# Half the memory for POOL's transfer descriptors in a two-layer graph network

## What was changed

```diff
-    nc = _bacc.Bacc("TRN2", target_bir_lowering=False, num_devices=1)
+    nc = _bacc.Bacc("TRN2", target_bir_lowering=False, num_devices=1, dynamic_dma_scratch_size=8192)
```

## What the kernel has to compute

```python
# layer 0, with h = relu(layernorm(x)); inputs = h, 8 relations, 4 heads of 64
feat_all = jnp.einsum('ni,rhid->rnhd', inputs, conv_weights)
feat_src_e = feat_all[edge_type, edge_src]
feat_dst_e = feat_all[edge_type, edge_dst]
el = jnp.sum(feat_src_e * attn_l[edge_type], axis=-1)
er = jnp.sum(feat_dst_e * attn_r[edge_type], axis=-1)
e = jax.nn.leaky_relu(el + er, negative_slope=LEAKY_SLOPE)
m = jax.ops.segment_max(e, edge_dst, num_segments=N_NODES)
ex = jnp.exp(e - m[edge_dst])
denom = jax.ops.segment_sum(ex, edge_dst, num_segments=N_NODES)
alpha = ex / denom[edge_dst]
h = jax.ops.segment_sum(alpha[..., None] * feat_src_e, edge_dst, num_segments=N_NODES)
h = h.reshape(N_NODES, OUT_FEAT) + h_bias
# x = x + h; layer 1, with node_feats = relu(layernorm(x))
W = jnp.einsum('rb,bio->rio', comp, basis)
h_all = jnp.einsum('ni,rio->nro', node_feats, W)
msgs = h_all[src, edge_types]
agg = jax.ops.segment_sum(msgs, dst, num_segments=node_feats.shape[0])
rgcn_out = agg + node_feats @ loop_w + h_bias
h = jax.nn.gelu(rgcn_out + node_feats, approximate=False)
# layernorm of h with gamma and beta, and x = x + that
```

## Baseline

| | |
|---|---|
| time, median of 3 runs | 3606.76 us (3606.55 to 3608.61) |
| time of the profiled execution | 3613.38 us |
| its span in the profile | 3611.7 us |
| TensorE, matmuls | 2074.0 us busy, 57% of the span |
| POOL | 2014.6 us busy, 56% |
| VectorE | 1536.2 us busy, 43% |
| mean granted TensorE clock | 0.702 |

### Profiler output for the unedited kernel

How to read it: one execution, slowest core, us unless ns; L and a number is a source line. 1 busy time by engine, 2 the same in 40 slices (tenths; PEclk the granted TensorE clock), 3 DMA queues, 4 the chain that set the end, 5 groups by cost and what they waited for, 6 DMA issues and landing times.

```text
span 3611.7 us, 26416 instructions
## 1 busy us (share of the span) xinstructions
PE 2074.0 (57%) x8092; PEld 1432.8 (40%) x8092; DVE 1536.2 (43%) x3220; ACT 664.0 (18%) x1202; POOL 2014.6 (56%) x2138
## 2 busy tenths in 40 slices
PE   7873565756566666657575766344445444445445
PEld 6762343434344343434343443133324233333324
DVE  6663464545454554554454543122323222323324
ACT  4423222222222222323222211000000000000001
POOL 6636554454545454554545433666666666766664
PEclk9985666767777676767676778566657666666657
DMA  7355433343434343434343324333333333333332
GB/s 229 146 201 151 114 104 102 113 120 104 127 105 123 103 125 104 124 105 124 101 124 103 111 69 134 90 93 93 98 92 99 100 93 93 102 93 96 97 92 71
DMA packets 168507, 403.13 MB, mean 112 GB/s; under 512 B 49742, under 2 KB 75821, under 8 KB 160683
## 3 DMA queue, kind: packets, MB, share of 16 engines
q0 software_dynamic: 95312, 261.58, 26.2%
q1 hardware_dynamic: 73050, 139.85, 11.1%
HBM read 325.41 MB, written 75.86 MB: 111 GB/s over the span
## 4 chain that ended last, share of the span: by engine, by line
another core or an unknown queue 35%; PE 30%; DVE 21%; issue 9%; ACT 2%; DVEq 2%; POOL 1%; DMA 0%; ACTq 0%; SPq 0%; POOLq 0%
PE PB L1837 16%; DVE ACC L1321 5%; DVE Z L1349 5%; PE PB L1948 4%; PE PB L1789 3%; PE PB L1912 3%; DVE OHZ L1531 2%; DVE ERM L1330 1%; ACT L1597 1%; DVEq L1297 1%; PE PB L1953 1%; POOL Z L834 1%; DVE OHZ L1339 1%; PE PB L1951 1%
## 5 line engine op out<-in xcount | busy, mean ns | idle before, releaser
L834 POOL DMA_INDIRECT Z<-tab,KI x1963 | 1859.0, 947 | 1431.9 <-PE PB L1837 640.9
L1837 PE MATMUL PB<-Z,OHZ 128*128 128x260 f32 (+1 forms) x3926 | 1270.7, 470 | 1136.2 <-issue 836.2
L1837 PEld LDWEIGHTS PB<-Z,OHZ 128*128 128x128 f32 x3926 | 874.2, 232 | 1457.2 <-issue 1033.1
L1321 DVE TENSOR_TENSOR ACC<-ACC,PB 128x260 f32 (+1 forms) x997 | 421.8, 423 | 1701.3 <-remote 1314.4
L1349 DVE TENSOR_TENSOR Z<-Z,PB 128x2048 f32<-128x2048 f32 (+1 forms) x125 | 284.1, 2273 | 0.1
L1948 PE MATMUL PB<-w,ht 128*128 128x512 f32 x480 | 259.6, 702 | 1.8 <-ACT ht L1707 1.8
L1896 PE MATMUL PB<-OHZ,ERG 128*32 128x256 bf16 x1494 | 120.8, 345 | 146.1 <-issue 135.6
L1912 PE MATMUL PB<-pick,ERM 128*128 128x16 f32 (+1 forms) x504 | 113.3, 375 | 135.4 <-DVE ERM L1330 135.4
L1681 ACT ACTIVATE ERG<-ER 128x96 bf16 x498 | 89.6, 267 | 546.2 <-PE PB L1896 527.8
L1769 ACT ACTIVATE ACC<-ACC 128x256 f32<-128x256 f32 x30 | 10.4, 406 | 905.1 <-DVE ACC L1321 820.5
L1912 PEld LDWEIGHTS PB<-pick,ERM 128*128 128x128 f32 (+1 forms) x504 | 109.9, 330 | 157.9 <-DVE ERM L1330 157.9
(11 more groups left out here) (333 smaller groups left out, 1493.9 us busy)
## 6 DMA issues: line engine op xcount, KB each, us to landing
OHZ<-dlt SPq DMA_DIRECT2D x31, 1024.0 KB
Z<-tab,KI POOLq DMA_INDIRECT x1963
tab<-st SPq DMA_DIRECT2D x120, 256.0 KB
tab<-Z SPq DMA_DIRECT2D x24, 1040.0 KB, 4.3
TD<-typ SPq DMA_DIRECT2D x31, 256.0 KB
tab<-Z SPq DMA_DIRECT2D x5, 1024.0 KB, 7.4
xn<-xb SPq DMA_DIRECT2D x30, 128.0 KB, 1.7
X<-xn SPq DMA_DIRECT2D x6, 640.0 KB
```

The costliest lines, as they stand in the source:

```text
L834: pool.indirect_dma_start(to, None, tab, at).then_inc(d_fe[g % 2][part(g, k) * layer], 16)
L1321: dv.tensor_tensor(a, a, bank(done + i)[:, 0:width], ALU.add).wait_op(*previous, "sem-ge").then_inc(*o.of(s_add))
L1837: last = pe.matmul(p, OH[:, slot, k + i, :], rows_, start=(i == 0), stop=(i == n - 1))
```

## Expected

Layer 1 was taken as bounded by a loop of POOL and TensorE, layer 0 more by TensorE. The sum was 3606.8 us plus nothing for the change, giving 3607 us, with a range of 3600 to 3618 us.

## On the chip

New time over old: 1.0019, so close to no change.

The kernel with 8,192 bytes took 3613.51 us in the median of 20 runs (3608.23 to 3618.53), and the kernel before 3607.04 us in 20 runs made beside them (3600.61 to 3610.96). The ratio is 1.0019, with a 95% interval of 1.0012 to 1.0026: slower by 6.5 us, a small difference and a clear one. It lies within 0.2%, if only just, and the interval reaches past that.

A forecast was written before the change was run, and what follows sets the result against it.

The forecast's parts named there:

- The forecast of no change beyond 0.2%: Whole kernel: 3607 us predicted; chance 0.81 of within 0.2%, 0.06 of faster and 0.13 of slower by more.
- the term put at nothing: Whole kernel: the change's own cost, added to 3606.8 us as nothing, since it neither removes nor adds work.
- It can cost time only if POOL finds the memory full, or pays at its end: POOL's descriptor writing: the only two ways to lose time, neither seen; gathers take 940 ns at least, 946 in the median.
- The queue drains four times as fast as it is filled, so the memory won't run full: Gather queue: its transfers keep the 16 engines busy 26.2% of the span, so only a few gathers should be outstanding.
- Layer 1 is bounded by a loop in which POOL issues a gather every 1.25 us and pauses for TensorE: Layer 1: 0.95 us busy plus 0.30 us of issue per gather, with pauses until TensorE frees part of Z.
- The pauses 32 gathers apart come from the kernel's own waits: POOL's long pauses: they come a group of 32 gathers apart and are explained by the kernel's waits for TensorE.
- The rival, that the 35 waits with an unknown releaser (146.8 us) are waits for descriptor memory and would double: POOL's waits: strongest way to slower, up to 3754 us; no own chance, slower by over 0.2% had 0.13.
- The price of more ends, 13 us at most: Descriptor memory's end: at 0.65 us each, the longest gather's excess over the median, some twenty more ends add 13 us.

## Review

### Why the prediction was right, and what it missed

**The cause of the measured outcome.** The kernel became slower by 6.5 us (ratio 1.0019, 1.0012 to 1.0026), and it is the size of 8,192 bytes that does it. With 8,192 bytes and an unused buffer that puts every other buffer back in its place, the ratio was still 1.0025 (1.0013 to 1.0038). With 4,096 bytes and the buffers where the change puts them it was 0.9990 (0.9979 to 1.0002), and with 12,288 bytes 0.9998 (0.9988 to 1.0007). A lower clock it is not: layer 1 had a granted clock of 0.65 in both traces. What goes with the loss is one latency. After a pause in layer 1, POOL resumes 0.594 us behind the semaphore update that frees it, where it was 0.259 us. It does so in all four traces with 8,192 bytes and in none with 4,096, 7,168, 9,216, 12,288 or 16,384.

**How far that is shown.** That the size costs the time is shown by the runs. That the slow restart is the way it costs the time is argued, not shown. For it speaks that it comes and goes with the loss and that layer 1 is where the traces before and after differ: its 32 pauses hold 7.5 us more (159.2 for 151.7), and layer 1 is 7.4 us longer, with layer 0 2.4 us shorter and the end 0.9 us longer. The 0.335 us at 32 pauses would be 10.7 us, an estimate of the most that it can add there. Against a simple sum speaks another chip: with both kernels profiled once more, the pauses held only 1.3 us more (165.2 for 163.9), so a later restart can be given back by a shorter wait. Layer 1 was 4.6 us longer there, of which some 3 us are gathers of 949 ns for 946 in the median; and the end behind the last gather took 39.7 us for 26.9, with 27 additions of VectorE left for 20. All four traces with 8,192 bytes have this long end, but two of the seven others have it too, so that it may be an effect of the slow restart or a rival to it. A run that was to delay POOL on purpose, with a memset per group, failed to delay it and took 1.0002 of the time, so no run shows the price of such a delay by itself. Why POOL resumes later with just this size, and only in layer 1, stays open. It is not where in the memory the pauses fall to within a few gathers: with four gathers more in front of layer 1 the latency was the same 0.594 us and the ratio 1.0035.

**The forecast of no change beyond 0.2%: right, but near its edge.** 3607 us was forecast and 3613.5 us measured, inside the range of 3600 to 3618 us. The sum was 3606.8 us plus nothing, and the term put at nothing was 6.5 us. That it stayed under 0.2% (7.2 us) is partly luck: the same change took 1.0023 of the time on another chip, and three of the four ratios with 8,192 bytes are above 1.002.

**"It can cost time only if POOL finds the memory full, or pays at its end": this is the step that failed.** Neither happened with 8,192 bytes. The gather still took 946 ns in the median, the gaps stayed at 0.30 us, and in layer 0 POOL's pauses resumed as before. The size cost time all the same, and the sign that comes with it is in a third place that the prediction didn't list, the latency from a semaphore to POOL's next gather. It couldn't be read as a risk from the kernel before, where it was a steady 0.259 us.

**The queue drains four times as fast as it is filled, so the memory won't run full: right for half the memory, as far as the gathers' times show.** Even a quarter of the memory cost nothing. With 4,096 bytes POOL did stop at every 32nd gather of layer 0, for about 2.6 us or more, and layer 0 took 1860.2 us where the unchanged kernel took 1858.2. There the memory seems to run full, but POOL's pauses of layer 0 held no more in all (610.8 us for 612.6), since it waited that much less for TensorE.

**Layer 1 is bounded by a loop in which POOL issues a gather every 1.25 us and pauses for TensorE: it fits the traces.** The 967 gathers of layer 1 at 1.25 us and the 151.7 us of its pauses make up its 1360.3 us, and 1367.7 us with 159.2 us of pauses after. What the prediction put at nothing is how fast POOL gets going again behind each pause.

**The pauses 32 gathers apart come from the kernel's own waits: right.** The number of pauses in layer 1 was 32 before and after, every one at a gather with a wait for TensorE's semaphore in front of it.

**The rival, that the 35 waits with an unknown releaser (146.8 us) are waits for descriptor memory and would double: wrong.** With half the memory they fell to 24 and 106.7 us, while the waits put down to TensorE rose from 74 to 80. Under both labels, every pause of layer 1 in the trace before has an update of TensorE's semaphore 0.258 to 0.260 us ahead of the restart, so they are waits for TensorE; that the label depends on which updates the profile recorded is a guess.

**The price of more ends, 13 us at most: the wrong mechanism.** The longest gather, 1592 ns, is one of the first of layer 0 and has nothing to do with the memory's end; in every trace here the longest lies between 1527 and 1592 ns.

### What to carry to other kernels

A resource that never runs short can still have a cost when it is resized: before an odd size is adopted to win SBUF room, time a neighbouring size as well. Here 4,096 and 12,288 bytes were timed at no loss, and 7,168 and 9,216 bytes, with one execution each, had the fast restart. When two traces of a slightly slower kernel have nearly the same span, compare them stage by stage from landmarks such as a layer's first and last gather, and measure the latency from a release to a restart against the recorded updates of the semaphore. An engine that waits for the same semaphore is a rougher clock: POOL resumed 0.10 to 0.23 us behind VectorE's latest addition at the pauses of layer 1 in the trace before, and 0.00 to 0.57 us behind it in the trace after. And set a trace's own time beside the median of the runs first: here the trace before is of an execution 6.3 us above it.

### What the runs showed of the hardware that was not expected

- POOL's latency from a semaphore update to the start of the gather that it frees is constant to a few ns (0.258 to 0.260 us at the 31 pauses of layer 0 with a lone update, in the trace before), and in layer 1 it was 0.335 us longer with 8,192 bytes of descriptor memory, though not with five other sizes between 4,096 and 16,384. The kernel's text is otherwise the same, and the traces before and after have 26,416 instructions each.
- With 4,096 bytes POOL stopped at every 32nd gather of layer 0. At most stops the last packet of the gather before had ended 1.4 to 1.5 us after that gather's end, and POOL resumed 2.6 to 2.8 us after it. Layer 1, with rows of 1,024 instead of 1,040 bytes, showed no such stops.
- A word-sized memset of 0.09 us between two gathers cost POOL nothing, since the 0.30 us gap between them absorbed it: the gathers around it started 1.25 us apart, as elsewhere.
